# Cross-attention with an image branch: the last tile's output operand turned by TensorE instead of by DMA, and its store in two halves

**Profiler page.** One profiled execution on the slowest core, in us unless ns is written; L12 is line 12 of the kernel. 1 busy time (PEld: TensorE's weight loads), 2 busy tenths in 40 slices (PEclk: granted clock), 3 DMA queues, 4 the chain that ended last, 5 costly groups with the idle time before them and its releaser, 6 DMA issues.

```text
span 788.4 us, 24513 instructions
## 1 busy us (share of the span) xinstructions
PE 702.5 (89%) x7773; PEld 593.3 (75%) x7773; DVE 652.7 (83%) x2524; ACT 585.9 (74%) x1657; POOL 447.3 (57%) x504
## 2 busy tenths in 40 slices
PE   5999757898999999999999999999999999999775
PEld 3667557787888888787788888878888888888663
DVE  4578966988889888888888988888888889888874
ACT  2136388887888888888888888888888888888761
POOL 3210023665666676766666666666666666676544
PEclk9999969999999999999999999999999999999999
DMA  8676334556666556656566676666556666565522
GB/s 319 232 195 185 69 96 116 135 140 136 150 150 152 136 140 150 144 142 140 142 145 153 153 150 146 154 151 150 140 140 145 150 150 152 133 143 135 121 63 80
DMA packets 187938, 114.78 MB, mean 146 GB/s; under 512 B 149016, under 2 KB 165416, under 8 KB 187888
## 3 DMA queue, kind: packets, MB, share of 16 engines
q1 hardware_dynamic: 187888, 114.15, 58.7%
HBM read 57.38 MB, written 20.97 MB: 99 GB/s over the span
## 4 chain that ended last, share of the span: by engine, by line
PE 44%; DVE 22%; ACT 12%; issue 10%; DMA 6%; SPq 3%; POOL 2%; DVEq 1%; ACTq 0%; POOLq 0%
PE ps L1321 13%; PE ps L1348 11%; DVE area L1063 6%; ACT area L699 5%; ACT area L810 5%; PE ps L1366 5%; PE ps L1309 4%; DMA area<-area 3%; PE ps L1274 3%; DVE area L1043 3%; PE ps L1297 2%; PE ps L1333 2%; PE ps L1357 2%; DVE area L876 2%; DMA xT<-x_hl 2%
## 5 line engine op out<-in xcount | busy, mean ns | idle before, releaser
L810 ACT ACTIVATE area<-ps,area,row_c 128x150 f32<-128x150 f32 x640 | 256.1, 486 | 1.3
L699 ACT ACTIVATE area<-ps 128x512 f16<-128x512 f32 (+4 forms) x400 | 172.3, 431 | 91.9 <-PE ps L1297 34.3
L1348 PE MATMUL ps<-t_main,area 128*128 128x187 f16 x1920 | 187.2, 247 | 12.9 <-ACT area L699 11.6
L596 POOL TENSOR_TENSOR area<-area 128x128 f16<-128x128 f32 x160 | 67.8, 424 | 203.4 <-ACT area L699 195.6
L1348 PEld LDWEIGHTS ps<-t_main,area 128*128 128x128 f16 x1920 | 160.4, 98 | 29.5 <-issue 24.3
L1063 DVE CUSTOM_DVE_ANT_0 area<-ps,area 128x150 f32<-128x150 f32 x640 | 161.1, 307 | 12.4 <-PE ps L1357 12.3
L1321 PE MATMUL ps<-wo_hl,area 128*128 128x320 f16 x960 | 152.5, 302 | 12.2 <-DMA area<-area 11.0
L1043 DVE TENSOR_REDUCE area<-ps 128x4 f32<-128x600 f32 x160 | 124.6, 779 | 32.1 <-PE ps L1309 26.5
L1297 PE MATMUL ps<-xT,wq_hl 128*128 128x128 f16 x2400 | 146.7, 221 | 4.6 <-DMA xT<-x_hl 4.6
L1297 PEld LDWEIGHTS ps<-xT,wq_hl 128*128 128x128 f16 x2400 | 140.2, 99 | 6.0 <-issue 3.0
L1054 DVE TENSOR_TENSOR area<-ps,area 128x512 f16<-128x512 f32 x160 | 110.0, 687 | 35.7 <-ACT area L699 34.5
(11 more groups left out here) (111 smaller groups left out, 818.4 us busy)
## 6 DMA issues: line engine op xcount, KB each, us to landing
area<-q_back SPq DMA_DIRECT2D x128, 160.0 KB, 3.3
x_in<-in_x SPq DMA_DIRECT2D x32, 320.0 KB, 3.2
q_back<-area SPq DMA_DIRECT2D x32, 320.0 KB, 2.2
area<-in_x SPq DMA_DIRECT2D x32, 320.0 KB, 3.1
out<-area SPq DMA_DIRECT2D x32, 320.0 KB, 2.3
area<-area SPq DMA_TRANSPOSE x224, 2.3
area<-in_L_xattn_W_k SPq DMA_DIRECT2D x2, 1280.0 KB, 11.1
area<-in_L_xattn_W_v SPq DMA_DIRECT2D x1, 2560.0 KB, 18.0
```

The lines of the kernel that those rows point to most:

```text
L699: return nc.scalar.activation(o, i, ACT.Copy, scale=scale)
L810: last = nc.scalar.activation(e[:, g, j, :], src, ACT.Exp, bias=s_bias[:, par, j // 2, j % 2:j % 2 + 1], scale=row_c[:, u:u + 1])
L1348: nc.tensor.matmul(ps[:, BANK_N + pr, hh * W:(hh + 1) * W], eT[:, par, e_part, j * P:(j + 1) * P], t_main[:, t_part, b, g * HG + j, :], st ...
```

**Starting point.**

| | before |
|---|---|
| time, median of 3 runs | 790.81 us (789.39 to 793.9) |
| the profiled execution's own time | 790.2 us |
| span of the profile | 788.4 us |
| mean granted TensorE clock | 0.983 of full |
| busy: TensorE, VectorE, ScalarE, GpSimd | 89%, 83%, 74%, 57% |
| transposes on TensorE, float32 128x128 (L1366) | 640, 97.6 us busy together |
| image products of tile 31 on TensorE (L1333) | begin at 784.22 us |
| store of a tile by DMA (L487), issue to landing | 2.2 to 2.4 us |
| transposing DMAs, 224 in all, issue to landing | 2.3 us in the median |

**Task.**

```python
q = heads(hidden_states @ W_q)
k_t = heads(text_ehs @ W_k)
v_t = heads(text_ehs @ W_v)
probs_t = softmax(einsum('bhsd,bhtd->bhst', q, k_t) * attn_scale)
text_out = einsum('bhst,bhtd->bhsd', probs_t, v_t)        # to [B, S, 640]
attn_scores = einsum('bhsd,bhnd->bhsn', q, k_ip) * attn_scale
qsem = l2norm(einsum('bhst,bte->bhse', probs_t, text_ehs))
sem = einsum('bhse,bne->bhsn', qsem, l2norm(ip_ehs))
probs_ip = softmax(attn_scores + 0.5 * sem) * spatial_mask[None, None, :, None]
ip_out = einsum('bhsn,bhnd->bhsd', probs_ip, v_ip)        # to [B, S, 640]
out = (text_out + ip_out) @ W_out + b_out + hidden_states
```

**Patch.** After the loop, tile 31 no longer goes through `o_hl` and the DMA for its text part. TensorE turns the float32 text with five transposes into the banks of the scores, ScalarE and VectorE copy the high and the low part out of PSUM into `xT`, and the product is summed in the banks of the main product (`BANK_N`) and not in `BANK_M`. The image operand is turned by two matmuls with a float16 identity into `BANK_T` and copied to `oT` by ScalarE. TensorE interleaves this with the products of tile 30. On GpSimd the bias add of tile 30 goes ahead of its image low part. The store of tile 31 goes in two halves of 320 columns, each after its own `y_ready`.

```diff
@@ -91,6 +91,7 @@
 
         ps = stack.enter_context(nc.psum_tensor("ps", [P, 8, 512], F32))
         ps_m = ps[:, BANK_M:BANK_M + 2, :].rearrange("p b n -> p (b n)")
+        ps_b = ps[:, BANK_B:BANK_B + 2, :].rearrange("p b n -> p (b n)")
 
 
         x_hl = sb("x_hl", [P, 2, C], F16)
@@ -197,6 +198,7 @@
         ip_inv = part(P, HEADS)
         ip_w = part(P, HEADS)
         p_ip = part(P, NHN)
+        ident_half = part(P, P, dt=F16)
 
 
 
@@ -255,6 +257,10 @@
             sem(n) for n in ("text_hi", "text_lo", "pip_hi", "pip_lo", "oT_go", "ld_text", "ld_pip", "ld_wv",
                              "y_psum", "res_ready"))
         y_ready = [sem("y_ready_0"), sem("y_ready_1")]
+
+        half_ident_ready, end_text_psum, end_text_hi, end_text_lo, end_pip_psum, end_pip = (
+            sem(n) for n in ("half_ident_ready", "end_text_psum", "end_text_hi", "end_text_lo",
+                             "end_pip_psum", "end_pip"))
 
         block = stack.enter_context(nc.Block())
 
@@ -480,13 +486,14 @@
             transpose_pip(NT - 2)
             residual_added(sp, NT - 2)
             sp.dma_start(x_res[:, 1, :], x_t[NT - 1]).then_inc(ld_res[1], 16)
-            transpose_text(NT - 1)
-            transpose_pip(NT - 1)
-            for n in (NT - 2, NT - 1):
-                residual_added(sp, n + 1)
-                sp.dma_start(out_t[n], y[:, n % 2, :]).then_inc(st_y[n % 2], 16)
+            residual_added(sp, NT - 1)
+            sp.dma_start(out_t[NT - 2], y[:, 0, :]).then_inc(st_y[0], 16)
+            for half in range(2):
+                cols = slice(half * HALF, (half + 1) * HALF)
+                sp.wait_ge(y_ready[half], NT)
+                sp.dma_start(out_t[NT - 1][:, cols], y[:, 1, cols]).then_inc(st_y[1], 16)
             for k in range(2):
-                sp.wait_ge(st_y[k], 16 * NT // 2)
+                sp.wait_ge(st_y[k], 16 * NT // 2 + 16 * k)
 
 
         @block.gpsimd
@@ -617,8 +624,8 @@
                         norm_inverse(n - 1, g - 3)
                     if g == 4 and not before(n, 1):
                         text_low(n - 1)
+            residual(NT - 2, 0)
             pip_low(NT - 2)
-            residual(NT - 2, 0)
             norm_inverse(NT - 1, 0)
             norm_inverse(NT - 1, 1)
             pip_low(NT - 1)
@@ -833,6 +840,7 @@
                 copy(o_hl[:, PIP:PIP + NHN], p_ip)
                 copy(o_hl[:, PIP + 2 * NHN:PIP + 3 * NHN], p_ip).then_inc(pip_hi, 1)
 
+            copy(ident_half, ident[:]).then_inc(half_ident_ready, 1)
             exps(0, 0, 0, 0)
             rest_high(0, 0, 0)
             for n, u, _b, _f in tiles(act):
@@ -863,9 +871,12 @@
                         exp_ip(n - 1)
             pip_high(NT - 2)
             copy_stats(NT * NG - 1, NG - 1, 1)
-            text_high(NT - 1)
+            act.wait_ge(end_text_psum, 1)
+            copy(xT[:, HI].rearrange("p c s -> p (c s)"), ps_b[:, 0:C]).then_inc(end_text_hi, 1)
             exp_ip(NT - 1)
             pip_high(NT - 1)
+            act.wait_ge(end_pip_psum, 1)
+            copy(oT[:, 2 * CC:].rearrange("p c s -> p (c s)"), ps[:, BANK_T, 0:2 * P]).then_inc(end_pip, 1)
 
 
         @block.vector
@@ -1119,7 +1130,7 @@
                     repeated(ip_w.rearrange("p (h a) -> p h a", a=1), 2, NIP), ALU.mult
                 ).then_inc(pip_ready, 1)
 
-            def add_residual(n, u, half):
+            def add_residual(n, u, half, bank=BANK_M):
 
                 cols = slice(half * HALF, (half + 1) * HALF)
                 dve.wait_ge(y_psum, 2 * n + half + 1)
@@ -1127,7 +1138,7 @@
                 if not before(n, 2):
                     dve.wait_ge(st_y[u], (n - u) * 8)
                 nc.vector.scalar_tensor_tensor(
-                    out=y[:, u, cols], in0=ps[:, BANK_M + half, 0:HALF], scalar=F(YM),
+                    out=y[:, u, cols], in0=ps[:, bank + half, 0:HALF], scalar=F(YM),
                     in1=x_res[:, u, cols], op0=ALU.mult, op1=ALU.add).then_inc(y_ready[half], 1)
 
             dve.wait_ge(rowc_ready, 4)
@@ -1168,15 +1179,16 @@
             nc.vector.tensor_tensor(text, stats[:, 1, :, 0:D],
                                     repeated(z_rho.rearrange("p (h a) -> p h a", a=1), 2, D), ALU.mult
                                     ).then_inc(text_ready, 1)
-            dve.wait_ge(text_hi, n + 1)
-            nc.vector.tensor_tensor(o_hl[:, TXT:PIP], text.rearrange("p h d -> p (h d)"), o_hl[:, 0:TXT],
-                                    ALU.subtract).then_inc(text_lo, 1)
+            dve.wait_ge(end_text_hi, 1)
+            nc.vector.tensor_tensor(xT[:, LO].rearrange("p c s -> p (c s)"), ps_b[:, 0:C],
+                                    xT[:, HI].rearrange("p c s -> p (c s)"), ALU.subtract
+                                    ).then_inc(end_text_lo, 1)
             add_residual(n - 1, 0, 0)
             add_residual(n - 1, 0, 1)
             tail_b(n, 1)
             tail_c(n, bass.ds(TPB - 1, 1))
-            add_residual(n, 1, 0)
-            add_residual(n, 1, 1)
+            add_residual(n, 1, 0, BANK_N)
+            add_residual(n, 1, 1, BANK_N)
 
 
 
@@ -1311,26 +1323,27 @@
                                             start=(j % 2 == 0), stop=True, skip_group_check=True)
                 last.then_inc(scores, 1)
 
-            def text_product(n, h, passes=PASSES):
+            def text_product(n, h, passes=PASSES, end=False):
 
                 cols = slice(h * HALF, (h + 1) * HALF)
                 for o_part, w_part in passes:
-                    if h == 0 and (o_part, w_part) == PASSES[0]:
+                    if h == 0 and (o_part, w_part) == PASSES[0] and not end:
                         pe.wait_ge(ld_text, 16 * (n + 1))
                     for c in range(CC):
-                        nc.tensor.matmul(ps[:, BANK_M + h, 0:HALF], oT[:, o_part * CC + c, :],
+                        nc.tensor.matmul(ps[:, (BANK_N if end else BANK_M) + h, 0:HALF],
+                                         xT[:, o_part, c, :] if end else oT[:, o_part * CC + c, :],
                                          wo_hl[:, w_part, c, cols],
                                          start=((o_part, w_part) == PASSES[0] and c == 0), stop=False)
 
-            def image_product(n, h, b):
+            def image_product(n, h, b, end=False):
 
                 cols = slice(h * HALF, (h + 1) * HALF)
-                if h == 0:
+                if h == 0 and not end:
                     pe.wait_ge(ld_pip, 16 * (n + 1))
                     if before(n, 1):
                         pe.wait_ge(ld_wv, 64)
                 for half in range(2):
-                    last = nc.tensor.matmul(ps[:, BANK_M + h, 0:HALF], oT[:, 2 * CC + half, :],
+                    last = nc.tensor.matmul(ps[:, (BANK_N if end else BANK_M) + h, 0:HALF], oT[:, 2 * CC + half, :],
                                             wv_rows[:, half, b, cols], start=False, stop=(half == 1))
                 last.then_inc(y_psum, 1)
 
@@ -1433,14 +1446,33 @@
                             pe.wait_ge(q_lo[0], n + 2)
                             pe.wait_ge(q_lo[1], n + 2)
                         queries(n + 2, range(4))
-            for n in (NT - 2, NT - 1):
-                residual_added(pe, n)
-                if n == NT - 2:
-                    main_product(NT * NG - 1, 1, NG - 1, B - 1)
-                for h in range(2):
-                    text_product(n, h)
-                for h in range(2):
-                    image_product(n, h, B - 1)
+            residual_added(pe, NT - 2)
+            main_product(NT * NG - 1, 1, NG - 1, B - 1)
+            for h in range(2):
+                text_product(NT - 2, h)
+            pe.wait_ge(text_ready, NT)
+            flat = text.rearrange("p h d -> p (h d)")
+            for c in range(CC):
+                last = nc.tensor.transpose(ps_b[:, c * P:(c + 1) * P], flat[:, c * P:(c + 1) * P], ident[:])
+            last.then_inc(end_text_psum, 1)
+            for h in range(2):
+                image_product(NT - 2, h, B - 1)
+            pe.wait_ge(end_text_hi, 1)
+            for h in range(2):
+                text_product(NT - 1, h, PASSES[:2], end=True)
+            pe.wait_ge(end_text_lo, 1)
+            for h in range(2):
+                text_product(NT - 1, h, PASSES[2:], end=True)
+            pe.wait_ge(half_ident_ready, 1)
+            pe.wait_ge(pip_lo, NT)
+            for half in range(2):
+                first = PIP + half * P
+                last = nc.tensor.matmul(ps[:, BANK_T, half * P:(half + 1) * P], o_hl[:, first:first + P], ident_half,
+                                        start=(half == 0), stop=True, skip_group_check=True)
+            last.then_inc(end_pip_psum, 1)
+            pe.wait_ge(end_pip, 1)
+            for h in range(2):
+                image_product(NT - 1, h, B - 1, end=True)
 
 
 _INS = ["x", "ctx_2048", "fside_S_0", "L0_xattn_W_q", "L0_xattn_W_k", "L0_xattn_W_v",
```

**Outcome.** The edit hardly moved the run time (-0.33%).

| | before | after |
|---|---|---|
| time, median (22 runs each) | 790.73 us (788.10 to 795.47) | 788.44 us (786.14 to 791.79) |
| ratio to before, 95% interval | | 0.9967 (0.9954 to 0.9980) |
| span of the profiled execution | 788.4 us | 789.6 us |
| mean granted TensorE clock in it | 0.983 | 0.983 |
| its own time | 790.2 us | 791.43 us |

The kernel is 2.3 us faster, as forecast (788.5 us), but its profiled execution took 3 us more than the median of its runs, and has a span 1.2 us longer than the one of before. So the two spans can't be set against each other. Both have one instruction that stands just ahead of the last tile's chains and that the change leaves alone: VectorE's scaling of the last tile's text, at 772.35 us before and at 774.19 us after. All stretches of the end are counted from its start here; what the change moves ahead of it isn't in them.

What follows compares the result with a forecast made beforehand. The prediction took one chain through the last tile's text operand, its transposing DMA and 30 matmuls as the bound; afterwards the image chain. Last adds 2.2 us earlier, plus half stores' 0.1 to 0.3: 790.81 - 2.3 = 788.5 us, range 786.5 to 790.8.

Steps and rivals of the forecast that it cites:

- the image chain: Last tile, image operand through VectorE, TensorE, ScalarE and GpSimd: sets the end after the change, in place of the text chain.
- five transposes on TensorE begin: TensorE turns the last tile's text between tile 30's products, at about 774.0 to 774.8 us, about 0.15 us each.
- text product ends: Last tile's 30 matmuls on TensorE: first 20 from 775.7 to 778.6 us, last ten end near 780.1 us.
- the image chain's first step on VectorE: Last tile on VectorE: begins near 777.5 us instead of 776.65, 0.9 us later, behind the copy and tile 30's residual adds.
- low part of the image operand done: Last tile's image operand: low part done at 780.9 us, against about 780.0 us before.
- last adds on VectorE begin: End of the last tile: VectorE's last adds start at 782.5 us instead of 784.69, 2.2 us earlier.
- The bias add: Last tile on GpSimd: takes 1.53 us, follows the image operand's low part and ends near 782.5 us.
- The two half stores: Last tile's store: the first half starts during the second add, giving perhaps 0.1 to 0.3 us more.
- The share of the clock: Last tile's text product on TensorE: costed at 4.25 us instead of the 5.91 us at granted clock 0.59.
- The step that failed: TensorE at tile 30: its product takes 4.25 us, and tile 31's text is turned from about 774.0 us.
- The other side: Steady part's phases shift, or TensorE's clock falls in new gaps: gain lost, 791.5 us; slower by over 0.5% had chance 0.04.

**Why the prediction was right, and where a step of it wasn't.**

The main cause of the 2.3 us is that the last tile's text operand no longer waits for its transposing DMA, and its product no longer runs behind the idle stretch that the DMA left on TensorE. Before, that was a transfer of 3.36 us and then 30 matmuls at a low clock, 5.91 us. With only the text operand put back on the DMA, the rest of the change kept, the kernel took 791.26 us against 791.75 us for the kernel before, a ratio of 0.9995 (0.9972 to 1.0019): the gain was gone. With only the image operand put back it took 788.88 us in the same comparison. The first of these kernels loses a little besides the text's turn: the image operand's turn then stands behind the text product and costs 0.76 us by its trace. After the change, an execution with TensorE at full clock had the turned text's product done 7.69 us after the start of VectorE's scaling of that text (779.36 - 771.67), against 12.03 us before (784.38 - 772.35). Stretches below are counted from that instruction, called the scaled text.

**Point by point.** Only part of those 4.3 us came through, because another chain took over: the one that forms the image operand on VectorE, ScalarE and GpSimd, here the image chain. The prediction said so, and its steps up to the last adds held within 0.3 us in that execution, counted from the start of the scaled text:

| step | forecast | measured |
|---|---|---|
| five transposes on TensorE begin | 1.65 us | 1.93 us |
| text product ends | 7.75 us | 7.69 us |
| the image chain's first step on VectorE | 5.15 us | 5.07 us |
| low part of the image operand done | 8.55 us | 8.42 us |
| last adds on VectorE begin (12.34 us before) | 10.15 us | 10.01 us |
| span ends (16.05 us before) | 13.75 us | 13.33 us |

- *The image chain sets the end.* Without the 30 matmuls of the last tile's text product the end stood no earlier: from the first transpose 11.57 us, against 11.35 and 11.40 us in two executions of the changed kernel. With the image chain moved ahead of the two residual adds of tile 30 on VectorE the same stretch was 10.52 us, 0.83 us less; the prediction had the chain 0.9 us later because of ScalarE's copy and those adds.
- *The bias add ends last.* GpSimd's bias add stands behind the image operand's low part, took 1.53 us and released the last adds in both executions of the changed kernel.
- *The two half stores.* A half store landed in 1.8 us, the whole one in 2.3 us. From the start of the last adds to the end of the span it was 3.32 us (785.0 - 781.68) against 3.71 us (788.4 - 784.69). The prediction gave 0.1 to 0.3 us; measured were 0.39 us.
- *The share of the clock.* The prediction took the low clock into its sum only by using full-speed durations. With TensorE kept busy by spare matmuls in the old kernel's gap, the last adds began 11.0 us after the scaled text (782.61 - 771.61) instead of 12.34 us. Counted in this order, 1.34 of the 2.33 us that the last adds gained are the clock, although the transfer took 0.33 us longer there, and 0.99 us are the transfer, cut short by the image chain. In another order the shares would differ, as the idle stretch that lowers the clock is the transfer's own. The time of that kernel, 0.9992 (0.9975 to 1.0010) of before, is too coarse to bear this out.
- *A gain that the prediction left out.* It put nothing on the bias add of tile 30, which the change moves ahead on GpSimd. In all eight profiled executions one VectorE instruction that began during this add ended 0.03 to 0.05 us behind it. Before, that was one of 1.12 us, which takes 0.19 us after the change; after, it is one of 0.79 us that took 0.24 us before. Counted from an instruction further ahead (VectorE's product of 128x80 at 767.65 us before, at 767.35 us after), the scaled text began after 4.70 us before and after 4.32 us in the execution at full clock, 0.38 us less. The kernel with spare matmuls, which has the old order on GpSimd, had 4.70 us, the changed kernel and its variants 4.31 to 4.40 us. No run changes this order alone. The lines, first before and then after:

```profile
770.16 1.54 POOL L589 TENSOR_TENSOR area<-area,bias_sb 128x640 f32<-128x640 f32 x1
...
770.62 1.12 DVE L1078 TENSOR_TENSOR area<-area 128x20 f32<-128x20 f32 x1 [0.36 <-ACT area L699]
```

```profile
767.73 1.53 POOL L596 TENSOR_TENSOR area<-area,bias_sb 128x640 f32<-128x640 f32 x1 [1.79 <-DVE area L1114]
...
768.51 0.79 DVE L887 TENSOR_SCALAR area<-area,mask_sb 128x20 f32<-128x20 f32 x1
...
770.87 0.19 DVE L1089 TENSOR_TENSOR area<-area 128x20 f32<-128x20 f32 x1 [0.36 <-ACT area L706]
```

**The step that failed.** The prediction took 4.25 us for tile 30's product as given and had the transposes begin near 774.0 us. In the first profiled execution of the changed kernel the granted clock fell to 0.50 (the 1.2 GHz level) in an idle stretch of 1.7 us *ahead* of that product, after three microseconds in which TensorE was 73, 37 and 99% busy. The product took 5.97 us, and the transposes began 4.06 us after the scaled text and not 1.93 us. Of these 2.13 us, 1.72 us are the slow product; the rest is that it started 0.42 us later, as the transfer of its own operand took 3.8 and not 3.4 us. The end then stood at 15.41 us, only 0.64 us better than before. Without the dip it was 13.33 us, 2.72 us better. Counted from the earlier 128x80 product it is 0.94 us with the dip and 3.10 us without. The forecast of 2.3 us lies between, so that the median of 788.44 us met 788.5 us this closely is in part luck. The clock was at 0.50 at this place in three of the six profiled executions of the changed kernel and its variants, and in neither execution of the kernel before, with and without the spare matmuls; that is too few to say how often it comes, or whether the change brings it.

The reason why a slow product of tile 30 holds up tile 31 is the order of work: the change puts the transposes into TensorE's own stream, behind that product. A waiting DMA needs no place in that stream. The Trainium skill has this rule on the page "PSUM — Partial Sum Buffer", section "Engine vs sequencer instructions": matmuls start and complete in program order. The trace agrees: the text stood ready at 775.01 us, and the transposes followed the last matmul of tile 30's text product at 778.25 us. In the kernel before the same dip would probably have been hidden (an estimate from its trace): tile 30's product ended at 774.04 us, 4.3 us ahead of the landing of tile 31's operand at 778.34 us.

**The other side.** The feared loss through a shifted steady part or low clocks in new gaps didn't come as a loss: the interval of the ratio, 0.9954 to 0.9980, lies below 1. The dip ahead of tile 30's product, together with the later transfer, took 2.1 us of the gain in one execution.

**What stays open.** With only the image operand put back on DMA, the trace shows 1.67 us more from the scaled text to the end, but the kernel's time, 788.88 us or 0.9962 (0.9942 to 0.9981) of before, is not above that of the changed kernel (0.9967 and 0.9944 in two comparisons). So the share of the image operand's turn in the gain isn't settled. With the operand on TensorE and the image chain moved ahead of tile 30's adds as well, the kernel took 787.14 us in the same comparison, 1.7 us less; the move is 0.83 us of that by its trace, and the times are too coarse for the rest.

**What to carry to other kernels.**

Where the last tile has nothing to hide behind, its transfers count in full, and so does the clock that TensorE drops to while it waits for them. Turning a small operand on TensorE took both away where no other dip came: five float32 128x128 transposes and the copy out of PSUM took 0.71 and 0.70 us where the DMA took 3.36 us. The Trainium skill's page "VectorE: DVE Perf Modes", section "The three transpose paths", has the same order for one 128x128 bfloat16 block: 390 ns on TensorE, 1309 ns by DMA.

Before such a change is costed, follow the next chain to its end: here 4.3 us came off the text chain and 2.3 us off the last adds, because a side chain through VectorE, ScalarE and GpSimd ended 2 us behind it. Ask too what now stands ahead in the engine that takes the work over: here a slow product of the tile before.

For a gain of 0.3% don't set whole spans against each other: the times of single runs spread over more than 5 us. Count from an instruction that both kernels share, and choose it ahead of everything that was reordered; the one chosen first here missed 0.38 us. Then take more than one profile: two executions of the changed kernel differed by 2.1 us from the scaled text on, and by 0.05 us from the first transpose on.

**What the runs showed of the hardware that was not expected.**

- The same stretch of TensorE work was followed by a fall of the granted clock to 0.50 in one execution of the changed kernel and by none in the other: three microseconds 73, 37 and 99% busy in the one and 73, 36 and 100% in the other, then 1.73 us idle in both.
- A VectorE instruction on 128x20 values that began during GpSimd's bias add (1.5 us) ended 0.03 to 0.05 us behind it in all eight profiles, and took 0.79 or 1.12 us in place of 0.24 or 0.19 us. Other VectorE instructions ran at their usual length beside the same add, as a reduction of 0.24 us, 0.19 us after the add's start in the execution at full clock.
- Transposing DMAs within the core's memory: the image operand (256 columns of float16) landed in 2.27 us, the text operand (1280 columns) in 3.36 us and, in the kernel with the gap filled, in 3.69 us. I had expected one price for both.
- TensorE, left idle for 3.2 us while the image operand came by DMA, ran the four image products in 1.25 us instead of 0.72 us, at a clock of 0.50.
